# Turning attention probabilities by a crossbar DMA transpose in place of TensorE

**Trace summary.** One profiled execution on the slowest core, in us unless ns is written; L12 is line 12 of the kernel. 1 busy time (PEld: TensorE's weight loads), 2 busy tenths in 40 slices (PEclk: granted clock), 3 DMA queues, 4 the chain that ended last, 5 costly groups with the idle time before them and its releaser, 6 DMA issues. The chain is left out here.

```text
span 1533.4 us, 24319 instructions
## 1 busy us (share of the span) xinstructions
PE 1507.2 (98%) x8336; PEld 1104.0 (72%) x8336; DVE 670.0 (44%) x1435; ACT 663.8 (43%) x1367; POOL 350.6 (23%) x250
## 2 busy tenths in 40 slices
PE   7999999999999999999999999999999999999998
PEld 5788888888887788888788885544468854444786
DVE  5777777767774638722133564311210042121012
ACT  5677777777885333223235432311123322111332
POOL 4455455454662333444100000000000000000000
PEclk9999999999999999999999999999999999999999
DMA  8456465464763423233233331222222214222122
GB/s 265 132 144 167 107 159 147 127 176 107 179 187 132 157 83 96 83 124 95 76 97 89 90 90 56 83 68 82 70 67 76 89 55 142 77 80 85 50 74 96
DMA packets 67511, 167.12 MB, mean 109 GB/s; under 512 B 9968, under 2 KB 9968, under 8 KB 67440
## 3 DMA queue, kind: packets, MB, share of 16 engines
q1 hardware_dynamic: 67440, 166.18, 37.1%
HBM read 124.19 MB, written 8.39 MB: 86 GB/s over the span
## 5 line engine op out<-in xcount | busy, mean ns | idle before, releaser
L1688 PE MATMUL f_bank<-x2t_hi,gu 128*128 128x512 f16 x896 | 339.6, 379 | 1.1 <-PEq L1234 1.1
L1688 PE MATMUL f_bank<-x2t_lo,gu 128*128 128x512 f16 x896 | 339.6, 379 | 0.0
L610 PE MATMUL proj<-t_hi,w_hi 128*128 128x512 f32 x432 | 185.4, 429 | 8.1 <-DVE t_lo L485 8.1
L610 PE MATMUL proj<-t_lo,w_hi 128*128 128x512 f32 x432 | 171.2, 396 | 0.0
L610 PE MATMUL proj<-t_hi,w_lo 128*128 128x512 f32 x432 | 170.7, 395 | 0.0
L286 POOL TENSOR_TENSOR w_lo<-w_raw,w_hi 128x1024 fp32r<-128x1024 f32 x53 | 127.8, 2412 | 169.8 <-ACT w_hi L341 169.8
L1688 PEld LDWEIGHTS f_bank<-x2t_hi,gu 128*128 128x128 f16 x896 | 87.7, 98 | 106.8 <-issue 1.8
L1688 PEld LDWEIGHTS f_bank<-x2t_lo,gu 128*128 128x128 f16 x896 | 87.7, 98 | 105.1
L1731 PE MATMUL f_bank<-wd,h_hi 128*128 128x512 f32 x416 | 162.2, 390 | 0.0
L1731 PE MATMUL f_bank<-wd,h_lo 128*128 128x512 f32 x416 | 161.9, 389 | 0.0
L1598 DVE SCALAR_TENSOR_TENSOR gated<-f_bank,gated 128x512 f32<-128x512 f32 x56 | 38.7, 692 | 246.3 <-PE f_bank L1688 246.3
(11 more groups left out here) (150 smaller groups left out, 2534.8 us busy)
## 6 DMA issues: line engine op xcount, KB each, us to landing
stack<-qk SPq DMA_DIRECT2D x256, 128.0 KB, 2.4
gu<-in_gate_up SPq DMA_DIRECT2D x56, 512.0 KB, 3.5
w_raw<-in_wqkv SPq DMA_DIRECT2D x48, 512.0 KB, 4.8
dw_raw<-in_dense SPq DMA_DIRECT2D x42, 512.0 KB, 3.5
ctx_raw<-in_ctx SPq DMA_DIRECT2D x64, 256.0 KB, 2.7
wd_raw<-in_down SPq DMA_DIRECT2D x56, 256.0 KB, 2.6
x_raw<-in_x_t SPq DMA_DIRECT2D x16, 256.0 KB, 4.0
att_t_scratch<-att_t SPq DMA_DIRECT2D x16, 256.0 KB, 5.0
```

The costliest lines, as they stand in the source:

```text
L610: last = nc.tensor.matmul(proj[(par + kind) % 2][:, :], w_half[a][:, kind, c, :], x_half[b][:, batch, c, :], start=(n % (3 * C) == 0), sto ...
L1688: last = nc.tensor.matmul(bank[:, :], gu[:, p, g, c, :], x2t_half[half][:, b, c, :], start=(c == 0 and half == HI), stop=(c == C - 1 and h ...
```

**Starting point.**

| | us |
|---|---|
| median of three runs | 1535.53 |
| lowest and highest | 1534.77, 1536.83 |
| profiled execution, from its first instruction to its last (span) | 1533.4 |
| TensorE busy (98% of the span) | 1507.2 |
| VectorE busy (44%) | 670.0 |
| ScalarE busy (43%) | 663.8 |
| GpSimd busy (23%) | 350.6 |

**Task.**

```python
x = layernorm(x + attn(x)); x = layernorm(x + xattn(x, ctx)); x = layernorm(x + ffn(x))   # x: (2, 512, 1024)

def attn(x, w_qkv, b_qkv, w_out, b_out):          # 32 heads of 32 columns, all fp32
    q, k, v = split(x @ w_qkv.T + b_qkv)          # each (2, 32, 512, 32)
    scores = q @ k.T / sqrt(32) + alibi[None, :, None, :]
    scores = where(causal, scores, -1e9)
    probs = softmax(scores)                       # (2, 32, 512, 512)
    return (probs @ v).reshape(2, 512, 1024) @ w_out.T + b_out
```

**Change tried.** The high and low fp16 parts are formed from `probs` in SBUF, one ScalarE and one VectorE instruction per head, into `p_half`. The sync engine then issues one transposing transfer per head, from 128 partitions of 2560 fp16 values, which writes all twenty turned blocks to `pt_half`. The factor 2^15 goes into the exponent's bias, the two flip banks become a third score bank and a second output bank, and `qk`, `x_raw` and some other buffers are placed elsewhere. The copies into `stack` are issued around the turns.

```diff
-PROB_UP = 2.0 ** 15
+PROB_UP_LN = 15.0 * math.log(2.0)
...
-    pt_half = [sb("pt_hi", [P, 2, HEAD_COLS], fp16), sb("pt_lo", [P, 2, HEAD_COLS], fp16)]
+    p_half = sb("p_half", [P, 2, 2, HEAD_COLS], fp16)
+    pt_half = sb("pt_half", [P, 2, 2, KEY_BLOCKS, P], fp16)
...
-        score = [bank("score0"), bank("score1"), None]
-        flip = [bank("flip0"), bank("flip1"), None]
-        score[2], flip[2] = score[0], flip[0]
-        o_ps = bank("o_ps")
+        score = [bank(f"score{k}") for k in range(3)]
+        o_ps = [bank("o_ps0"), bank("o_ps1")]
...
+            def turn_probs(s, j):
+                h, slot = (s - 1) * HG + j - 1, (j - 1) % 2
+                sp.wait_ge(p_done, h + 1)
+                sp.sem_inc(sp_passed, 1)
+                wait(sp, o_done, h - 1)
+                sp.sem_inc(sp_passed, 1)
+                sp.dma_start(pt_half[:, slot, :, :, :].rearrange("p a k q -> p (a k) q"),
+                             p_half[:, slot, :, :].rearrange("p a n -> p (a n)"),
+                             transpose=True).then_inc(pt_in[slot], 16)
...
             def step(s, par, batch):
...
+                if has(s, -2):
+                    turn_probs(s, 0)
                 if works(s, 1):
                     load_w(s + 1, V)
...
+                if has(s, -1):
+                    turn_probs(s, 1)
+                    turn_probs(s, 2)
                 if has(s, 0):
                     wait(sp, qk_done, s * 2 + 2)
...
                     wait(sp, scored, (s - 1) * HG * 3)
-                    for j in range(HG):
...
+                    stack_head(s, par, 0)
+                if has(s, -1):
+                    turn_probs(s, 3)
+                if has(s, 0):
+                    for j in range(1, HG):
+                        stack_head(s, par, j)
...
                     if has(s, -1 if j else -2):
-                        for k, (lo, hi) in enumerate(PIECE_AT):
-                            act.wait_ge(flipped, h * 3 + k + 1)
...
-                            nc.scalar.activation(pt_half[HI][:, (j - 1) % 2, lo:hi], flip[k][:, 0:hi - lo],
-                                                 ACT.Copy, scale=PROB_UP).then_inc(pt_hi_done, 1)
...
+                        h, slot = (s - 1) * HG + j - 1, (j - 1) % 2
+                        act.wait_ge(exp_done, h + 1)
+                        if not (isinstance(h, int) and h < 2):
+                            act.wait_ge(pt_in[slot], ((s - 1) * 2 + (j - 1) // 2) * 16)
+                        nc.scalar.activation(p_half[:, slot, HI, :], probs[:, slot, :], ACT.Copy).then_inc(p_hi_done, 1)
...
-            def pt_lo(h, j, k):
...
+            def p_lo(h, slot):
+                dve.wait_ge(p_hi_done, h + 1)
+                nc.vector.tensor_tensor(p_half[:, slot, LO, :], probs[:, slot, :], p_half[:, slot, HI, :],
+                                        ALU.subtract).then_inc(p_done, 1)
...
-                    if flips:
-                        flip_piece(h - 1, (j - 1) % 2, 0)
-                        flip_piece(h - 1, (j - 1) % 2, 1)
...
-                        pe.wait_ge(pt_done, (h - 2) * 3 + 3)
+                        pe.wait_ge(pt_in[head % 2], ((s - 1) * 2 + (j - 2) // 2 + 1) * 16)
...
-                        wait(pe, o_sum_done, h - 2)
+                        wait(pe, o_sum_done, h - 3)

```

More of the change, by code:

```diff
@@ L23 @@
 from contextlib import ExitStack
+import math
 B, T, D = 2, 512, 1024
@@ L54 @@
     PIECE_AT.append((_first, HEAD_COLS))
+KEY_BLOCKS = HEAD_COLS // P
 HI, LO = 0, 1
@@ L70, in wait, with attention @@
         engine.wait_ge(semaphore, count)
-def attention(nc, sem, place, at, at_rest, consts, qkv_bias, x_half, dense_fetch, dram):
+def attention(nc, sem, place, at, at_rest, at_top, consts, qkv_bias, x_half, dense_fetch, dram):
     fp32, fp32r = mybir.dt.float32, mybir.dt.float32r
@@ L92, in sb @@
         return t
-    x_raw = sb("x_raw", [P, XR, T], fp32)
     w_raw = sb("w_raw", [P, 3, C, P], fp32)
+    bias_tile = sb("bias_tile", [P, 2, T], fp32)
     w_half = [sb("w_hi", [P, 3, C, P], fp32r), None]
+    v_t = sb("v_t", [P, T], fp32)
+    v_rest = sb("v_rest", [P, TB, HG, HD], fp32)
     at = at_rest
     w_half[LO] = sb("w_lo", [P, 3, C, P], fp32r)
-    qk = sb("qk", [P, 4, T], fp32r)
     stack_at = at
@@ L105, in attention @@
     y_early, _ = place("y_early", [P, EARLY, T], fp32, stack_at)
-    v_t = sb("v_t", [P, T], fp32)
     v = sb("v", [P, 2, TB, HG, VP, HD], bf16)
-    v_rest = sb("v_rest", [P, TB, HG, HD], fp32)
-    bias_tile = sb("bias_tile", [P, 2, T], fp32)
     probs = sb("probs", [P, 2, HEAD_COLS], fp32)
-    pt_half = [sb("pt_hi", [P, 2, HEAD_COLS], fp16), sb("pt_lo", [P, 2, HEAD_COLS], fp16)]
+    p_half = sb("p_half", [P, 2, 2, HEAD_COLS], fp16)
+    pt_half = sb("pt_half", [P, 2, 2, KEY_BLOCKS, P], fp16)
     top = sb("top", [P, 2, TB], fp32)
@@ L120, in attention @@
     zero = sb("zero", [P, 1], fp32)
+    assert at <= at_top, (at, at_top)
+    at = at_top
+    qk = sb("qk", [P, 4, T], fp32r)
+    x_raw = sb("x_raw", [P, XR, T], fp32)
     ident = consts[:, IDENT:IDENT + P]
@@ L145, in attention @@
     exp_done = sem("exp_done")
-    flipped = sem("flipped")
-    pt_hi_done = sem("pt_hi_done")
-    pt_done = sem("pt_done")
+    p_hi_done = sem("att_p_hi_done")
+    p_done = sem("att_p_done")
+    pt_in = [sem(f"pt_in{k}") for k in range(2)]
+    sp_passed = sem("sp_passed")
     o_done = sem("o_done")
@@ L197, in attention @@
         proj = [bank("proj0"), bank("proj1")]
-        score = [bank("score0"), bank("score1"), None]
-        flip = [bank("flip0"), bank("flip1"), None]
-        score[2], flip[2] = score[0], flip[0]
-        o_ps = bank("o_ps")
+        score = [bank(f"score{k}") for k in range(3)]
+        o_ps = [bank("o_ps0"), bank("o_ps1")]
         misc = bank("misc")
-        o_parts = o_ps[:, 0:TB * VP * HD].rearrange("p (b x c) -> p b c x", b=TB, x=VP)
+        o_parts = [o[:, 0:TB * VP * HD].rearrange("p (b x c) -> p b c x", b=TB, x=VP) for o in o_ps]
         misc_v = misc[:, :].rearrange("p (b h c) -> p b h c", b=TB, h=HG)
@@ L237, in _, with stack_head @@
             load_w(1, K)
+            def turn_probs(s, j):
[7 more added lines that the diff above has]
+                             transpose=True).then_inc(pt_in[slot], 16)
+            def stack_head(s, par, j):
+                for r in range(4):
+                    a, b = r // 2, 2 + r % 2
+                    rows, to = slice(HD * j, HD * j + HD), slice(HD * r, HD * r + HD)
+                    sp.dma_start(stack[to, par, j, :, :].bitcast(fp32),
+                                 qk[rows, a:b + 1:b - a, :].bitcast(fp32)).then_inc(stacked[j], 16)
             def step(s, par, batch):
@@ L273, in step @@
                     sp.wait_ge(w_done, 3 * UNITS + EARLY)
+                    sp.wait_ge(biased, HEADS * 3)
                     dense_fetch.start(sp)
@@ L389, in step @@
                         wait(act, att_stored, (s - 2) * 16)
-                        nc.scalar.activation(att_t[:, :], misc[:, :], ACT.Copy, scale=1.0 / PROB_UP).then_inc(att_t_done, 1)
+                        nc.scalar.activation(att_t[:, :], misc[:, :], ACT.Copy).then_inc(att_t_done, 1)
                     if has(s, -1 if j else -2):
-                        h = (s - 1) * HG + j - 1
-                        for k, (lo, hi) in enumerate(PIECE_AT):
-                            act.wait_ge(flipped, h * 3 + k + 1)
-                            if k == 0:
-                                wait(act, o_done, h - 1)
-                            nc.scalar.activation(pt_half[HI][:, (j - 1) % 2, lo:hi], flip[k][:, 0:hi - lo],
-                                                 ACT.Copy, scale=PROB_UP).then_inc(pt_hi_done, 1)
[L400 to L411, removed]
+                        h, slot = (s - 1) * HG + j - 1, (j - 1) % 2
[3 more added lines that the diff above has]
+                        nc.scalar.activation(p_half[:, slot, HI, :], probs[:, slot, :], ACT.Copy).then_inc(p_hi_done, 1)
+                    if j == 1 and has(s, 0):
+                        qk_hi(s, Q)
+                    if j == 0 and has(s, -1):
+                        v_first(s, par)
+                        v_second(s, par)
                     if j == 2 and has(s, 0):
@@ L500, in bias_scores @@
                     dve.wait_ge(bias_done, h + 1)
-                    wait(dve, flipped, (h - 1) * 3)
                 dve.wait_ge(scored, h * 3 + k + 1)
@@ L540, in step @@
                             wait(dve, att_done, ((s - 1) if j == 3 else (s - 2)) * 2 + head // 2)
-                        nc.vector.tensor_reduce(o_sum[:, head % 2, :, :], o_parts, mybir.AxisListType.X,
+                        nc.vector.tensor_reduce(o_sum[:, head % 2, :, :], o_parts[head % 2], mybir.AxisListType.X,
                                                 ALU.add).then_inc(o_sum_done, 1)
@@ L554, in step @@
                             ALU.mult).then_inc(att_done, 1)
-                    scores, flips = has(s, -1), has(s, -1 if j else -2)
```

(21 more changed lines are left out.)

**After the run.** Run time went up by 8.1%.

The kernel became slower: 1661.19 us (median of 4 runs, 1652.64 to 1663.3) against 1536.18 us before, a ratio of 1.0805 (95% interval 1.0779 to 1.0832). The forecast was 1500 us, faster. The profiled execution took 1660.28 us; its span is 1658.5 us.

A forecast was written before the change was run, and what follows sets the result against it. TensorE was taken as the limit at 28.1 us a unit; without flips, transfers would bound it at 24.7 us. Of at most 54 us saved over 16 units about 35 us was expected, giving 1500 us, range 1455 to 1610.

The forecast's parts named there:

- TensorE is the limit: Attention stage: TensorE busy for all 80.00 us of each 80 us stretch, a unit of four heads taking 28.1 us.
- 91.2 us of its work go: TensorE in attention: the flip matmuls removed, 5.7 us of a unit, all on the path, alone leaving 22.4 us a unit.
- the splits on ScalarE and VectorE change place: ScalarE drops 95.1 us, VectorE 110.6 us; each gets a similar-rate pass, going from three quarters busy to near nine tenths.
- the added transfer is 2.4 us a head: DMA engines: one 0.66 MB turn per head at 268 GB/s takes 2.4 us, four take 9.8 us a unit.
- makes the DMA engines the next limit: Attention unit: 14.9 us existing transfers plus 9.8 us turns give 24.7 us, above TensorE's 22.4; saving at most 54 us.
- The Trainium skill's 261 GB/s: DMA rate for the turn: the skill's figure was said to leave the sum made at 268 GB/s the same.
- The strongest other way: DMA engines: turns at half rate, 4.9 us each, make a unit 34.5 us, ending near 1638 us; slower overall given 0.41.

The follow-up runs named there:

- run 31: Not a label: "that run", then a count, 31 of 64 `neg_top`. The run is the changed kernel with plain copies and both waits eased, 1597.27 us.

**Why the prediction was wrong.**

The prediction said: TensorE is the limit and 91.2 us of its work go; the splits on ScalarE and VectorE change place and "follow closely"; the added transfer is 2.4 us a head and makes the DMA engines the next limit; so 1500 us. It took 1661.2 us.

**The main cause, about half of the loss, is a ring of waits and not load.** The step that failed is the one on the splits: they were weighed as busy time (three quarters busy, then nine tenths) and not followed through the order of the two instruction streams. A head's exponential and its high part on ScalarE, its low part, the next head's last bias piece and the next maximum on VectorE run one after another, and on that maximum waits the next exponential. From the start of an exponential to the end of the next maximum, added over the four heads of a unit (mean of twelve units, from the third on), this took 25.4 us of a unit of 27.8 us in the kernel before, where TensorE's flips were part of it, and 33.8 us of 35.5 us in the kernel after. The time that ScalarE stood idle ahead of the exponentials went from 11.7 to 94.2 us.

The runs show it with the transfers out of the way. With plain copies in place of the turns, one head more time for each of them, and scores that wait for no copy of their own unit (old values in both places), TensorE hardly waited for transfers (3.8 us), and the kernel still took 1597.3 us, 61 us more than before, with this ring at 31.7 us of a unit of 31.9 us. With the low part then moved behind the next maximum it took 1521.4 us, and ScalarE's idle time ahead of the exponentials fell from 133.5 to 27.0 us. Those 75.9 us are the largest single step that any run showed, and the one that turns slower into faster. The ring was cut in that eased kernel only; cutting it alone in the changed kernel was not tried.

Why the ring grew is in part only worked out. In the kernel before, two of the low part's three pieces already stood ahead of the maximum. Of the 6.3 us that a unit's ring gained up to the eased kernel, about 4.8 us are VectorE instructions, the maximum's last one above all, that stand still beside a GpSimd subtraction (told of at the end); some 1.5 us are left for the new form of the splits, one high and one low instruction in turn in place of overlapping pieces. By that sum the eased kernel's unit without these stops would be some 27.1 us, no longer than before; so the new order hurt above all in that it lets VectorE meet GpSimd. The move of the low part took away both, the place in the ring and most of the meetings, so no run separates them.

**The rest is the way to the output through the sync queue.** In the changed kernel the output matmul of a head waits until split, queue and turn are through, and the two heads of time that the pipeline leaves for this are too short: TensorE waited 99.8 us for turns. Given one head more (old values), the same kernel took 1609.8 us, 51.4 us less. This wait and the ring feed each other: ScalarE's copy of k stands between a split and the next exponential, and waits for the projection that TensorE has not reached. In one unit it waited 4.4 us there, in the round that took longest (214.4 to 224.0 us). That one round of the four gained 3.6 of the 7.7 us by which a unit grew (7.4 to 11.0 us, mean of the same twelve units); the other three, which wait for no projection, gained the rest.

**The prices.** The flips did go from TensorE, as was said. The turn was mis-sized: its queue's share of all engines went from 37.1% of 1533.4 us to 48.4% of 1658.5 us. If all other traffic took as long as before, that is an estimate of 234 us or 3.65 us a turn (179 GB/s), not 2.4 us; a plain copy of the same bytes, by the same sum, 1.42 us. The Trainium skill's 261 GB/s (DMA: Bandwidth & Descriptors, Latency and other measured facts), quoted in the prediction, is given there for a non-contiguous middle dimension, with about 350 to 400 GB/s for the contiguous case. Neither agrees with these 179 GB/s. No term of the prediction's sum was the turn's price at the sync queue: 2.9 to 6.3 us to issue one turn, 0.5 us for the plain copy. But the conclusion drawn from the price, that the DMA engines are the limit, was wrong: with the bytes of the stack's copies halved the engines were 0.73 to 0.79 busy and the kernel took 1659.0 us, no less. With four large stack copies a unit for sixteen small ones it took 1603.0 us: what counted in these copies was the time of their issues, not their bytes.

**The strongest other way** in the prediction, a turn at half the rate (4.9 us) that makes the DMA engines the limit at 1638 us, came nearest in time, by luck: with a plain copy in the turn's place the kernel still took 1622.9 us, and with the bytes of the stack's copies halved it was no faster.

**What TensorE lost besides waiting.** Its granted clock fell from 1.00 to between 0.87 and 0.90 in the attention (windows from 60 to 500 us). After a wait of 5.6 us the matmuls ran at the lower of the two levels (1.2 GHz) for some 3 us, in the run with plain copies and both waits for transfers eased, in order of time, with the idle time in brackets:

```profile
219.55 1.11 PE L683 MATMUL misc<-consts,v_t 128*128 128x128 f32 x4 [5.58 <-ACT v_t L412]
...
220.68 0.63 PE L629 MATMUL proj<-t_hi,w_hi 128*128 128x512 f32 x1
221.10 0.63 PE L629 MATMUL proj<-t_lo,w_hi 128*128 128x512 f32 x1
...
223.22 0.39 PE L629 MATMUL proj<-t_hi,w_hi 128*128 128x512 f32 x1
223.45 0.40 PE L629 MATMUL proj<-t_lo,w_hi 128*128 128x512 f32 x1
```

The granted clock was 0.50 from 219.6 to 222.8 us and 0.99 from 223 to 230 us; matmuls start 0.42 us apart at first, and 0.23 us apart from 223.22 us on. So an idle TensorE cost more than its idle time here.

**What to carry to other kernels.**

Work moved from the limiting engine to engines with room is weighed by the chains that it lengthens, before it is weighed by busy time: write down, for one turn of the pipeline, which instruction of each engine must end before which of the other, in program order, and add up any ring that closes. Here the limiting engine hid a ring of 25.4 us in its 27.8 us a unit; with work taken from it the ring, grown longer, was the new limit. Look also at what else will run beside each instruction once the order has changed. Where two engines hand one item to and fro, produce what the other side needs next (here the maximum) ahead of what only a later stage needs (the low part).

**What the runs showed of the hardware that was not expected.**

VectorE instructions whose operands all lie in SBUF were held up by GpSimd's `w_lo` subtraction beside them. In one head of the run with plain copies and eased waits, the maximum's last instruction (`neg_top`) began at 238.11 us and took 2.12 us, to the end of a GpSimd instruction that had begun at 237.81 us and took 2.39 us; alone it takes 0.17 us. In that run 31 of the 64 `neg_top` took more than 0.4 us, and every one of them ends with such a subtraction; the 33 short ones meet none. The low part takes 1.49 us alone, 2.6 us when it meets one, 3.4 us at most. The split of before, with one operand in PSUM, never took more than 0.69 us for 512 columns, though 33 of its 192 instructions began while `w_lo` was at work. The Trainium skill (SBUF — State Buffer, Who interferes with whom) says that VectorE and GpSimd share a pair of SBUF ports under an exclusive lock; the traces agree. In the run with waits eased and the ring uncut, `neg_top` took 67.1 us in all, 12.2 us in the kernel before; that and the low part's excess over 64 x 1.49 us are 77 us, 4.8 us of each unit's ring. In the changed kernel the same sum is 45 us. No run took GpSimd's work away, so that share is worked out and not shown.

The issue of a transposing transfer holds the sync queue itself, 2.9 us at the least for 0.66 MB, so that whatever stands behind it in the queue waits that long before it is even issued.
